# Moving the second layer's value tiles into the two normalisation gaps around a feed-forward, and dealing its rounding and low part out anew

## The chip, the cores and the metric

One Trainium2 chip, all 8 NeuronCores; the program is the same on each. Two cores share one of four sequences, each does one half of the heads and of the output columns. The metric is the device time in microseconds (us) of the slowest core; a smaller number is better. Engines: TensorE (PE) multiplies matrices, VectorE (DVE), ScalarE (ACT) and GpSimd (POOL) work elementwise, SyncE (SP) issues DMAs. Each runs its own queue in order, and semaphores tie them together.

## The reference, cut to what matters

Two layers of cross-attention with a gated residual, each followed by a feed-forward with a gated residual. The change touches the first feed-forward and the projections of the second attention:

```python
def ffn0(x):                       # after a layernorm of x
    hidden = x @ W1 + b1           # 512 x 1024 per sequence
    imag = w_imag * sin(theta + hidden * 0.1)
    q = hidden + (cos(theta) * w_real + sin(theta) * w_imag) * imag * 0.1
    return relu(q) @ W2 + b2
def xattn1(query, ctx):            # 16 heads of 16, softmax, then Wo
    Q, K, V = query @ Wq.T + bq, ctx @ Wk.T + bk, ctx @ Wv.T + bv
    ...
x = x + tanh(g_ffn[0]) * ffn0(layernorm(x))
x = x + tanh(g_xattn[1]) * xattn1(layernorm(x), ctx)
```

K and V of the second attention depend on the context alone, so they can be made at any time before it.

## The kernel before

Four blocks follow each other, with a meeting of all engines between two of them: attention of layer one (`attention_layer(k, a, 0)`), first feed-forward (`ffn_layer`), attention of layer two (`attention_layer(k, a, 1)`), and an expert layer. All tiles have 128 partitions; `NT` is 4 (token tiles), `KC` 2 (halves of the 256 features), `FT` 8 (tiles of 128 of the 1024 hidden features). 32-bit products that have to be exact are made of parts: a high part, and a low part that is the difference.

**First normalisation gap** (start of `ffn_layer`). VectorE and ScalarE normalise x. Meanwhile TensorE makes the first key block of layer two (`pe_unit(pe, 1, 0, ...)`, L161) and six filler matmuls (`fill`, L1569), which only keep it at work. When all four tiles are normalised it transposes them (L1108). ScalarE takes the high part of the transposed input (L1154), then the key block's two copies (L170, L171), loads the table of Sin (L1561) and begins the loop; VectorE takes the low part (L1200).

**The loop** runs over f = 0 to 7, and each step is a 128x512 tile. TensorE makes `hb` with six matmuls (L1118). ScalarE: `turns` (L1160), an angle as a number of turns. VectorE: `whole` (L1204) adds and subtracts ROUND (12582912.0), which rounds to whole turns; `frac` (L1207) is turns minus whole. ScalarE: `sine` of frac (L1167). VectorE: `mix` (L1215), hidden plus coefficient times sine, and `hid` (L1222), relu of it. ScalarE: the high part, relu into `hidp` (L1173). GpSimd: the low part, `hid` minus high (L1253). TensorE: y, twelve matmuls for each f (L1131), which begin after the sixth tile, since `hb` has HB = 6 banks. In the loop's iterations 8 and 9 TensorE also makes the four value tiles of layer two (`pe_values`, L297, and L300 for the bias), in two banks of `hb`; the second key block (L161) is made at f = 3. After the loop ScalarE copies the values three ways (L310, L313, L315) and GpSimd makes their rests (`rest_values`, L320). Before and within the loop GpSimd cuts the first key block in three parts (`cut_unit`, L177, L179, L181) and adds the output bias b2 to x (L1249). VectorE, after its loop, scales `mu` of the expert layer and splits it (L1226 to L1233). When y is done VectorE adds it to x (L1237) and takes statistics (L1241); TensorE runs twelve fillers.

**Second normalisation gap** (start of `attention_layer(k, a, 1)`). TensorE runs fourteen fillers (L655), then the transposes (L659); ScalarE normalises, makes the values' mid parts (`act_mid`, L325), and copies the first half of the transposed input, VectorE the second (L941). Then TensorE makes the two query blocks. GpSimd cuts the second key block, adds the gated bias bo to x (L1016), makes the values' low parts (`pool_low`, L329) and cuts the second query block. SyncE stores and loads the parts of the second key block, then those of the query blocks (L200, L212).

**Second attention.** For head c and key tile: scores (L594), exp (L746), remainders on VectorE or GpSimd (L875, L1051), values (L625 to L631), and maxima ahead of time (L579, L856). At every second head GpSimd negates a pair's maxima (`negate`, L1032 to L1040), TensorE turns them (`turn_neg`, L637) and they come back by DMA as two rows of the query stack. `Combine.add` (L358, L362) runs on GpSimd after each four heads.

## Time and profile before

| what | us |
| --- | --- |
| median of 3 runs (lowest to highest) | 318.37 (317.15 to 322.24) |
| the profiled execution, its own time | 315.67 |
| its span on the slowest core (core 6) | 313.9 |
| spans of the 8 cores | 299.7 to 313.9 |
| TensorE, VectorE, ScalarE, GpSimd busy on core 6 | 269.6, 216.7, 164.1, 145.5 |
| first feed-forward, from the meeting before it to the one behind it | 138.9 to 181.8 |

The profile is of one execution, and rows are of its slowest core; times count from the start of its span. A row of a timeline gives start, length, engine, line, operation, output<-input, shape and count; consecutive equal instructions are merged, their ends overlap, and a bracket tells how long the engine was idle before and who ended that.

### The profile page before, as it was taken

The numbers are of one execution on the slowest core, as the hardware profiler recorded it, in microseconds if no ns is written. First come the engines' busy times: TensorE is split into PE (matmuls) and PEld (weight loads), VectorE is DVE, ScalarE is ACT, GpSimd is POOL, SyncE is SP. The second block draws the span as 40 slices with busy tenths as digits, with TensorE's granted clock in tenths as the row PEclk, the third lists the DMA queues.
The fourth block names the chain that finished last, engine by engine and source line by source line (L and its number), as shares of the span: only waits on it lengthen the run. The fifth ranks groups of instructions, "written<-read, shape, count | busy, mean of one in ns | idle before, by whom it ended". The sixth has DMA issues, their size and how long they took to land. (4 is left out here: it accounts for less than half of the span.)

```text
span 313.9 us, 5467 instructions; the slowest of 8 cores (299.7 to 313.9 us)
## 1 busy us (share of the span) xinstructions
PE 269.6 (86%) x2002; PEld 174.2 (55%) x2002; DVE 216.7 (69%) x435; ACT 164.1 (52%) x325; POOL 145.5 (46%) x191
## 2 busy tenths in 40 slices
PE   0459779997799999978889989779999998999895
PEld 0224344464466667646576833225777775647595
DVE  3946856653668889984999955897777749574203
ACT  3206746655346667737775453336777766333510
POOL 0922524644199979704634776046474746100000
PEclk9968999999679999999999999966999978999978
DMA  6699427299445461102500036340000000500000
GB/s 137 176 133 252 166 59 145 50 129 225 108 121 144 136 183 34 35 0 72 129 2 0 2 110 157 123 112 3 5 1 3 3 1 3 208 13 0 0 2 33
DMA packets 18039, 25.22 MB, mean 80 GB/s; under 512 B 1847, under 2 KB 13148, under 8 KB 17884
## 3 DMA queue, kind: packets, MB, share of 16 engines
q1 hardware_dynamic: 17724, 24.77, 31.5%
q8 instruction: 16, 0.26, 0.4%
q10 hardware_dynamic: 288, 0.10, 0.1%
q14 instruction: 11, 0.09, 0.1%
HBM read 20.12 MB, written 4.69 MB: 79 GB/s over the span
## 5 line engine op out<-in xcount | busy, mean ns | idle before, releaser
L746 ACT ACTIVATE prob<-a_sb 128x512 f32<-128x512 f32 x128 | 75.6, 597 | 49.2 <-PE a_sb L601 27.6
L1051 POOL TENSOR_TENSOR remn<-prob 128x512 f16<-128x512 f32 x52 | 58.1, 1123 | 47.8 <-ACT prob L746 47.7
L594 PE MATMUL a_sb<-qs,ks 98*128 98x512 bf16 x128 | 52.6, 412 | 3.5 <-DMA qs<-a_negT 1.8
L851 DVE CUSTOM_DVE_ANT_0 a_mb<-a_mb,a_slabh 128x512 f32<-128x512 f32 x64 | 42.8, 713 | 12.0 <-issue 11.9
L579 PE MATMUL a_mb<-ks,qs 96*128 96x512 bf16 x128 | 41.7, 410 | 7.2 <-DVE a_mx L851 3.1
L856 DVE TENSOR_REDUCE a_mx<-a_mb 128x2 f32<-128x1024 f32 x32 | 38.5, 1220 | 11.7 <-PE a_mb L579 11.6
L875 DVE TENSOR_TENSOR remn<-prob 128x512 f16<-128x512 f32 x44 | 41.6, 965 | 4.6 <-ACT prob L746 4.6
L629 PE MATMUL a_ob<-v,prob 128*128 128x49 bf16 x384 | 33.9, 190 | 2.5 <-DVE remn L875 2.5
L599 PE MATMUL a_sb<-a_slabh,anti 128*128 128x256 f32 (+1 forms) x64 | 36.0, 563 | 0.0
L625 PEld LDWEIGHTS a_ob<-v,prob 128*128 128x128 f32 x256 | 35.2, 201 | 0.6
L629 PEld LDWEIGHTS a_ob<-v,prob 128*128 128x128 bf16 x384 | 29.0, 101 | 9.2 <-DVE remn L875 3.0
L631 PE MATMUL a_ob<-v,remn 128*128 128x33 bf16 x384 | 32.4, 182 | 0.0
L625 PE MATMUL a_ob<-v,prob 128*128 128x17 f32 x256 | 32.3, 259 | 0.0
L631 PEld LDWEIGHTS a_ob<-v,remn 128*128 128x128 f16 x384 | 25.7, 100 | 11.9 <-issue 4.6
L601 PE MATMUL a_sb<-a_slabl,antih 128*128 128x256 f16 (+1 forms) x64 | 23.3, 363 | 0.0
L579 PEld LDWEIGHTS a_mb<-ks,qs 96*128 96x128 bf16 x128 | 12.1, 102 | 18.4 <-DVE a_mx L856 4.4
L177 POOL TENSOR_TENSOR prob<-prob,part 128x512 f32<-128x512 f32 x5 | 5.8, 1158 | 29.5 <-ACT part L171 26.3
L594 PEld LDWEIGHTS a_sb<-qs,ks 98*128 98x128 bf16 x128 | 15.5, 122 | 6.8 <-ACT v L315 1.9
L1569 PE MATMUL a_mb<-identb 128*128 128x512 bf16 x33 | 9.0, 409 | 9.0 <-POOL identb L1005 8.1
L1253 POOL TENSOR_TENSOR ff_hidp<-remn,ff_hidp 128x512 fp32r<-128x512 f32 x8 | 10.6, 1326 | 11.5 <-DVE remn L1222 11.5
L601 PEld LDWEIGHTS a_sb<-a_slabl,antih 128*128 128x128 f16 x64 | 6.3, 99 | 14.6 <-issue 12.4
L1131 PE MATMUL ff_yb<-w2p,ff_hidp 128*128 128x256 f32 x96 | 12.4, 284 | 2.2 <-ACT part L171 1.2
(243 smaller groups left out, 494.3 us busy)
## 6 DMA issues: line engine op xcount, KB each, us to landing
a_slabh<-bias_high SPq DMA_DIRECT2D x16, 320.0 KB, 5.6
a_slabl<-bias_low SPq DMA_DIRECT2D x16, 160.0 KB, 8.1
a_work<-in_L_ffn_W SPq DMA_DIRECT2D x8, 256.0 KB, 5.8
wt<-in_L_w SPq DMA_DIRECT2D x7, 256.0 KB, 6.1
key_stacks<-part SPq DMA_DIRECT2D x3, 384.0 KB, 2.5
qs<-query_stacks SPq DMA_DIRECT2D x2, 576.0 KB, 6.5
ks<-key_stacks SPq DMA_DIRECT2D x2, 576.0 KB, 7.3
qs<-in_L_ffn_w SPq DMA_DIRECT2D x1, 1024.0 KB
```

The costliest lines, as they stand in the source:

```text
L579: mm = pe.matmul(mbank[step % 2][:, m, :], k.qs[0:KROWS, d, t * P:t * P + P], k.ks[0:KROWS, d, :], start=True, stop=True)
L594: mm = pe.matmul(sbank[n % 2][:, :], k.ks[0:KALL, d, kt * P:kt * P + P], k.qs[0:KALL, d, :], start=True, stop=True)
L599: pe.matmul(sbank[n % 2][:, 0:cols], k.anti[:, :], slabh[:, d % NSLAB, x0:x0 + cols].bitcast(F32R), start=False, stop=True, skip_group_che ...
L601: mm = pe.matmul(sbank[n % 2][:, 0:cols], k.antih[:, :], slabl[:, d % NSLAB, x0:x0 + cols], start=False, stop=True, skip_group_check=True)
L625: mm = pe.matmul(obank[buf][:, qt * 64:qt * 64 + 1 + DH], prob[:, buf, kt, qt * P:qt * P + P], k.v32[:, WHOLE[layer].index(kt), d, :], sta ...
L629: pe.matmul(obank[buf][:, qt * 64:qt * 64 + VW], hi(buf, kt, qt), k.v[:, kt, d, :], start=kt == 0 and qt == 0, stop=False, skip_group_chec ...
L631: mm = pe.matmul(obank[buf][:, qt * 64:qt * 64 + VLO], remn[:, buf, kt, qt * P:qt * P + P], k.v[:, kt, d, 0:VLO], start=False, stop=kt == ...
L746: act.activation(prob[:, d % 2, kt, :], sbank[n % 2][:, :], ACT.Exp).then_inc(exp_done, 1)
L851: ins = dve.tensor_tensor_reduce(out=mbank[step % 2][:, m, :], in0=mbank[step % 2][:, m, :], in1=back, scale=1.0, scalar=LOWEST, op0=ALU.a ...
L856: dve.tensor_reduce(mx[:, p % 2, d % 2, 2 * g:2 * g + 2], mbank[step % 2][:, :, :], AX.X, ALU.max)\
L875: dve.tensor_tensor(remn[:, d % 2, kt, :], prob[:, d % 2, kt, :], high[:, d % 2, kt, 1::2], ALU.subtract).then_inc(lo_dve, 1)
L1051: pool.tensor_tensor(remn[:, c % 2, kt, :], prob[:, c % 2, kt, :], high[:, c % 2, kt, 1::2], ALU.subtract).then_inc(lo_pool, 1)
```

## The change

- The four value tiles leave the loop. Two are made in the first gap, ahead of two fillers (four fewer), in bank 3 of `hb`; two in the second gap, in place of its fourteen fillers. Their full copies lie in the unused half of `sel`. ScalarE copies the first pair in round 0 and makes their mid parts in round 3; GpSimd makes their rests and low parts during the loop.
- Rounding: VectorE adds ROUND for f < 3, ScalarE (Identity with a bias column `magic`) for f >= 3; one fused VectorE step makes frac = (rounded - ROUND) - turns, and the sign goes into the sine's scale.
- The low part of the hidden tile moves from GpSimd to VectorE.
- The second key block's cut, stores and loads move from the second gap into the feed-forward; the order on GpSimd is first cut, rests, lows, second cut, bias b2.
- The scaling of `mu` moves ahead of the loop and into round 0, its split into the second gap. VectorE copies both halves of the transposed input there.
- The bias bo is added to x at head 5 of the second attention instead of the second gap.

```diff
@@ -282,10 +282,12 @@
 
     def vfull(self, layer, t):
         if layer:
-            return self.k.prob[:, 0, KC + t // 2, t % 2 * D:t % 2 * D + D]
+            return self.k.v_spare[:, t * D:(t + 1) * D]
         return self.k.v_home(0)[:, t * D:(t + 1) * D]
 
     def vrest(self, layer, t):
+        if layer and t < 2:
+            return self.k.prob[:, 0, KC, t * D:(t + 1) * D]
         if layer:
             return self.k.remn[:, 1].bitcast(F32).rearrange("p a (b d) -> p (a b) d", d=D)[:, t, :]
         return self.k.v_home(1)[:, t * D:(t + 1) * D]
...
-                    store_parts(1)
-                    for n in range(2):
-                        load_stacks(1, n)
...
-                    k.fill(pe, mbank[1][:, 1, :], 14)
+                    for t in range(NT // 2, NT):
+                        pr.pe_values(pe, layer, t, obank[1][:, t % 2 * D:t % 2 * D + D])
...
+                    pe.wait_ge(pr.v_high, (layer + 1) * NT)
...
-                if not biased:
-                    for t in range(NT):
-                        pr.act_mid(act, layer, t)
...
+                    pr.act_values(act, layer, 1, obank[1][:, :])
                     pr.act_unit(act, layer, KC, unit_bank[KC][:, :])
                     pr.act_unit(act, layer, KC + 1, unit_bank[KC + 1][:, :])
+                    for t in range(NT // 2, NT):
+                        pr.act_mid(act, layer, t)
...
-                dve.wait_ge(turned, (layer + 1) * KC)
-                dve.tensor_copy(hT[:, 1, :], mbank[0][:, 1, :]).then_inc(turn_taken, 1)
+                for c in range(1 if biased else 0, KC):
+                    dve.wait_ge(turned, layer * KC + c + 1)
+                    dve.tensor_copy(hT[:, c, :], mbank[0][:, c, :]).then_inc(turn_taken, 1)
+                if not biased:
+                    dve.wait_ge(k.mu_done, 1 + KC)
+                    dve.tensor_copy(k.mup[:, 0], k.mu[:, :, :]).then_inc(k.mu_done, 1)
+                    dve.wait_ge(k.mu_done, 2 + KC)
+                    dve.tensor_tensor(k.mup[:, 1], k.mu[:, :, :], k.mup[:, 0], ALU.subtract).then_inc(k.mu_done, 1)
...
-                    pr.cut_unit(pool, layer, 1)
-
-                    pool.wait_ge(normed, (norm0 + 1) * NT)
-                    for t in range(NT):
-                        pool.tensor_tensor(k.x[:, t, :], k.x[:, t, :], k.vectors[:, 0, :], ALU.add).then_inc(k.bo_added, 1)
+                    for t in range(NT // 2, NT):
+                        pr.rest_values(pool, layer, t)
...
-                for t in range(NT):
+                for t in range(0 if biased else NT // 2, NT):
...
+                    if not biased and c == 5:
+                        for t in range(NT):
+                            pool.tensor_tensor(k.x[:, t, :], k.x[:, t, :], k.vectors[:, 0, :], ALU.add).then_inc(k.bo_added, 1)
...
+                for n in range(3):
+                    pr.sp_part(sp, 1, 1, n)
+                for n in range(2):
+                    pr.sp_stacks(sp, 1, 1, n)
...
-                k.fill(pe, hb[1][:, :], 6)
+                pe.wait_ge(k.mu_bv_in, 32)
+                for t in range(NT // 2):
+                    pr.pe_values(pe, 1, t, hb[VALUE_BANK][:, t * D:t * D + D])
+                k.fill(pe, hb[1][:, :], 2)
...
+                            if f == VALUE_BANK and n == 0:
+                                pe.wait_ge(pr.v_high, NT + 2)
...
-                    if f in (FT, FT + 1):
-                        pe.wait_ge(mixed, f - HB + 1)
-                        pe.wait_ge(k.bv_in, 16)
-                        for t in range(2 * (f - FT), 2 * (f - FT) + 2):
-                            pr.pe_values(pe, 1, t, hb[f % HB][:, t % 2 * D:t % 2 * D + D])
...
+                        if f >= DVE_ROUNDS:
+                            act.wait_ge(turns_done, f + 1)
+                            act.activation(rounded[:, f % 2, :], turns[:, f % 2, :], ACT.Identity, bias=k.magic[:, 0:1])\
+                                .then_inc(rounded_act, 1)
+                    if f == 0:
+                        pr.act_values(act, 1, 0, hb[VALUE_BANK][:, :])
                     if f == KEYS_AT + 1:
                         pr.act_unit(act, 1, 1, key_bank[1])
+                    if f == KEYS_AT:
+                        for t in range(NT // 2):
+                            pr.act_mid(act, 1, t)
                     u = f - 1
                     if 0 <= u < FT:
                         act.wait_ge(frac_done, u + 1)
-                        act.activation(sine[:, u % 2, :], frac[:, u % 2, :], ACT.Sin, scale=SIN_SCALE).then_inc(sin_done, 1)
+                        act.activation(sine[:, u % 2, :], frac[:, u % 2, :], ACT.Sin, scale=-SIN_SCALE).then_inc(sin_done, 1)
...
-                for n in range(2):
-                    pr.act_values(act, 1, n, hb[(FT + n) % HB][:, :])
...
+                dve.wait_ge(k.mu_root, 1)
+                dve.reciprocal(k.murec[:, :], k.murec[:, :]).then_inc(k.mu_done, 1)
+                dve.wait_ge(k.mu_done, 1)
                 for f in range(FT + 2):
                     if f < FT:
-                        dve.wait_ge(turns_done, f + 1)
-                        dve.tensor_scalar(whole[:, f % 2, :], turns[:, f % 2, :], ROUND, ROUND,
-                                          ALU.add, ALU.subtract).then_inc(whole_done, 1)
-                        dve.wait_ge(whole_done, f + 1)
-                        dve.tensor_tensor(frac[:, f % 2, :], turns[:, f % 2, :], whole[:, f % 2, :],
-                                          ALU.subtract).then_inc(frac_done, 1)
+                        if f < DVE_ROUNDS:
+                            dve.wait_ge(turns_done, f + 1)
+                            dve.tensor_scalar(rounded[:, f % 2, :], turns[:, f % 2, :], ROUND, None, ALU.add)\
+                                .then_inc(rounded_dve, 1)
+                            dve.wait_ge(rounded_dve, f + 1)
+                        else:
+                            dve.wait_ge(rounded_act, f - DVE_ROUNDS + 1)
+                        if f >= 2:
+                            dve.wait_ge(sin_done, f - 1)
+                        dve.scalar_tensor_tensor(out=frac[:, f % 2, :], in0=rounded[:, f % 2, :], scalar=ROUND,
+                                                 in1=turns[:, f % 2, :], op0=ALU.subtract, op1=ALU.subtract)\
+                            .then_inc(frac_done, 1)
+                    if f == 0:
+                        for c in range(KC):
+                            dve.tensor_tensor(k.mu[:, c, :], k.mu[:, c, :], k.murec[:, :], ALU.mult).then_inc(k.mu_done, 1)
...
-                dve.wait_ge(k.mu_root, 1)
-                dve.reciprocal(k.murec[:, :], k.murec[:, :]).then_inc(mu_done, 1)
-                dve.wait_ge(mu_done, 1)
-                for c in range(KC):
-                    dve.tensor_tensor(k.mu[:, c, :], k.mu[:, c, :], k.murec[:, :], ALU.mult).then_inc(mu_done, 1)
-                dve.wait_ge(mu_done, 1 + KC)
-                dve.tensor_copy(k.mup[:, 0], k.mu[:, :, :]).then_inc(mu_done, 1)
-                dve.wait_ge(mu_done, 2 + KC)
-                dve.tensor_tensor(k.mup[:, 1], k.mu[:, :, :], k.mup[:, 0], ALU.subtract)
+                        dve.wait_ge(full_done, u + 1)
+                        dve.wait_ge(relu_done, u + 1)
+                        if u >= HR:
+                            dve.wait_ge(y_made, u - HR + 1)
+                        dve.tensor_tensor(hidp[:, 1, u % HR, :], hid[:, u % HR, :], hidp[:, 0, u % HR, :],
+                                          ALU.subtract).then_inc(low_done, 1)
...
                 pr.cut_unit(pool, 1, 0)
+                pool.wait_ge(turned, KC)
+                for t in range(NT // 2):
+                    pr.rest_values(pool, 1, t)
+                for t in range(NT // 2):
+                    pr.pool_low(pool, 1, t)
+                pr.cut_unit(pool, 1, 1)
                 pool.wait_ge(normed, (norm0 + 1) * NT)
                 for t in range(NT):
                     pool.tensor_tensor(k.x[:, t, :], k.x[:, t, :], k.vectors[:, 1, :], ALU.add).then_inc(b2_added, 1)
-                for f in range(FT):
-                    pool.wait_ge(relu_done, f + 1)
-                    pool.wait_ge(full_done, f + 1)
-                    pool.tensor_tensor(hidp[:, 1, f % HR, :], hid[:, f % HR, :], hidp[:, 0, f % HR, :],
-                                       ALU.subtract).then_inc(low_done, 1)
-                pool.wait_ge(low_done, FT)
-                for t in range(NT):
-                    pr.rest_values(pool, 1, t)
```

## Rows read from the trace of the kernel before

**Rows 1.** Timeline of TensorE, first normalisation gap: start us, us, engine, line, operation.

```profile
140.69 1.46 PE L1569 MATMUL ff_hb<-identb 128*128 128x512 bf16 x6
142.74 1.09 PE L1108 MATMUL ff_hb<-const,prob 128*128 128x128 f32 x8 [0.60 <-ACT prob L1150]
```

**Rows 2.** Timeline of ScalarE, first steps of the loop.

```profile
147.10 1.25 ACT L1160 ACTIVATE prob<-ff_hb,phase 128x512 f32<-128x512 f32 x2
```

**Rows 3.** Timeline of VectorE, a round of the loop.

```profile
158.55 1.67 DVE L1207 TENSOR_TENSOR ff_frac<-prob,ff_whole 128x512 f32<-128x512 f32 x1
160.14 0.73 DVE L1215 SCALAR_TENSOR_TENSOR ff_mix<-ff_sine,coef,ff_hb 128x512 f32<-128x512 f32 x1
160.80 0.48 DVE L1222 TENSOR_SCALAR remn<-ff_mix,const 128x512 f32<-128x512 f32 x1
161.19 0.42 DVE L1204 TENSOR_SCALAR ff_whole<-prob 128x512 f32<-128x512 f32 x1
```

**Rows 4.** Timeline of VectorE, first rounds of the loop.

```profile
147.81 1.37 DVE L1204 TENSOR_SCALAR ff_whole<-prob 128x512 f32<-128x512 f32 x1 [2.45 <-ACT prob L1160]
...
152.25 0.73 DVE L1215 SCALAR_TENSOR_TENSOR ff_mix<-ff_sine,coef,ff_hb 128x512 f32<-128x512 f32 x1
...
153.35 0.69 DVE L1207 TENSOR_TENSOR ff_frac<-prob,ff_whole 128x512 f32<-128x512 f32 x1
```

**Rows 5.** Timeline of GpSimd in the feed-forward.

```profile
148.85 4.08 POOL L1249 TENSOR_TENSOR x<-x,vectors 128x256 f32<-128x256 f32 x4
...
158.33 1.34 POOL L1253 TENSOR_TENSOR ff_hidp<-remn,ff_hidp 128x512 fp32r<-128x512 f32 x1 [1.75 <-DVE remn L1222]
...
172.34 2.66 POOL L1253 TENSOR_TENSOR ff_hidp<-remn,ff_hidp 128x512 fp32r<-128x512 f32 x2 [0.43 <-DVE remn L1222]
```

**Rows 6.** Timeline of ScalarE, a round of the loop.

```profile
160.25 0.63 ACT L1167 ACTIVATE ff_sine<-ff_frac 128x512 f32<-128x512 f32 x1 [1.13 <-DVE ff_frac L1207]
160.91 0.72 ACT L1173 ACTIVATE ff_hidp<-ff_mix,const 128x512 fp32r<-128x512 f32 x1
```

**Rows 7.** Timeline of TensorE, end of the feed-forward and second gap.

```profile
164.32 1.02 PE L297 MATMUL ff_hb<-wt,ctxT 128*128 128x256 f32 x4
...
167.59 1.66 PE L1131 MATMUL ff_yb<-w2p,ff_hidp 128*128 128x256 f32 x12
...
172.35 5.87 PE L1131 MATMUL ff_yb<-w2p,ff_hidp 128*128 128x256 f32 x48
...
181.78 3.18 PE L1569 MATMUL a_mb<-identb 128*128 128x512 bf16 x14 [0.95 <-PEq L1093]
185.18 1.09 PE L659 MATMUL a_mb<-const,a_work 128*128 128x128 f32 x8 [0.23 <-DVE a_work L925]
```

**Rows 8.** Timeline of ScalarE, the values' copies behind the loop.

```profile
172.04 0.58 ACT L310 ACTIVATE prob<-ff_hb 128x512 f32<-128x512 f32 x1
...
173.28 0.61 ACT L310 ACTIVATE prob<-ff_hb 128x512 f32<-128x512 f32 x1
```

**Rows 9.** Timeline of GpSimd, second gap.

```profile
187.96 2.54 POOL L329 TENSOR_TENSOR v<-remn,v 128x256 bf16<-128x256 f32 x4
192.15 1.16 POOL L177 TENSOR_TENSOR prob<-prob,part 128x512 f32<-128x512 f32 x1 [1.65 <-ACT part L171]
```

**Rows 10.** Timeline of SyncE's DMA queue, second gap.

```profile
201.03 1.62 SPq L200 DMA_DIRECT2D query_stacks<-part  x3
```

**Rows 11.** Timeline of GpSimd, heads 5 and 6 of the second attention.

```profile
228.25 0.75 POOL L358 TENSOR_TENSOR co_small<-oraw 128x256 f32<-128x256 f32 x1
...
230.79 0.20 POOL L1040 TENSOR_TENSOR a_neg<-a_negf,a_neg 128x8 bf16<-128x8 f32 x1
```

**Rows 12.** Timeline of TensorE, head 7 of the second attention.

```profile
232.67 0.22 PE L637 MATMUL a_ob<-identb,a_neg 128*16 128x128 bf16 x1
```

**Rows 13.** Slices of core 6: slice, busy by engine, granted clock, DMA share, GB/s.

```profile
78.00:80.00 2.00, 0.00 (x0) 0.00 (x0) 1.27 (x4) 1.64 (x4) 0.00 (x0) 1.00 0.58 218
80.00:82.00 2.00, 1.77 (x13) 1.05 (x13) 2.00 (x10) 0.22 (x1) 0.00 (x0) 0.55 0.08 15
```

More of the change, by code:

```diff
@@ L306, in act_values @@
         if layer:
-            full = self.k.prob[:, 0, KC + n, :]
+            full = self.k.v_spare[:, n * S:(n + 1) * S]
         else:
@@ L396, in attention_layer @@
         x_in, ctx_in, w0_in = [s(f"x{i}") for i in range(2)], s("ctx"), [s(f"w{n}") for n in range(3)]
-        const_in, ident_in, keys_in, mu_in, ones_done, keys_done, stats, bias_scaled, bv_added = map(
-            s, ("const", "ident", "keysin", "mu", "ones", "keys", "stats", "biasscaled", "bvadded"))
+        const_in, ident_in, keys_in, ones_done, keys_done, stats, bias_scaled, bv_added = map(
+            s, ("const", "ident", "keysin", "ones", "keys", "stats", "biasscaled", "bvadded"))
         ext_cut, ext_stored = map(s, ("extcut", "extstored"))
@@ L1069, in ffn_layer @@
     norm0 = 1
-    stats0, turned, taken, x_low, mu_done, full_done = map(s, ("stats0", "turned", "taken", "xlow", "mu", "full"))
-    h_made, turns_done, whole_done, frac_done, sin_done, mixed, relu_done, low_done = map(
-        s, ("hmade", "turns", "whole", "frac", "sin", "mixed", "relu", "low"))
+    turned, taken, x_low, full_done = map(s, ("turned", "taken", "xlow", "full"))
+    h_made, turns_done, rounded_act, rounded_dve, frac_done, sin_done, mixed, relu_done, low_done = map(
+        s, ("hmade", "turns", "roundedact", "roundeddve", "frac", "sin", "mixed", "relu", "low"))
     y_made, y_taken, b2_added, stats = map(s, ("ymade", "ytaken", "b2added", "stats"))
@@ L1075, in ffn_layer @@
     KEYS_AT = 3
+    VALUE_BANK = 3
+    DVE_ROUNDS = 3
     HR = 4
@@ L1085, in ffn_layer @@
         turns = k.prob[:, 1, KC:KC + 2, :]
-        whole, frac, sine, mix = (sb(n, [P, 2, S]) for n in ("whole", "frac", "sine", "mix"))
+        rounded, frac, sine, mix = (sb(n, [P, 2, S]) for n in ("rounded", "frac", "sine", "mix"))
         hidp = sb("hidp", [P, 2, HR, S], F32R)
@@ L1182, in _ @@
                 for t in range(NT):
[L1183 to L1184 removed]
+                    dve.bn_stats(k.st[:, t, :], k.x[:, t, :]).then_inc(stats, 1)
+                dve.wait_ge(stats, NT)
                 for t in range(NT):
```

19 lines of the change are left out of this document (10 added, 9 removed).

## The prediction

> **What bounds the kernel now.** The change sits in the first feed-forward, in the two normalisation gaps around it and in the attention after it, so I read those stretches engine by engine in order of time. In the first gap TensorE makes one key block and six filler matmuls, and then sits idle for 0.60 us until ScalarE's last normalised tile is there; the transposes begin at 142.74 [rows 1]. From there the chain is transposes, split of the transposed input, the key block's copies, the Sin table, and the first `turns` on ScalarE at 147.10 [rows 2]. The loop of eight rounds then belongs to VectorE: it never rests between steps, and one round takes 3.06 us (from `frac` at 158.55 to the next rounding at 161.19, and that rounding's own 0.42) [rows 3]. More than half of that is `frac`, 1.67 us for a step which takes 0.69 us when GpSimd rests [rows 3, 4]; GpSimd's low part starts 0.22 us before it and lasts 1.34 us [rows 5]. ScalarE has room: its sine waits 1.13 us for `frac` in a round [rows 6]. At the end, however, the loop does not belong to VectorE. The last two low parts end at 175.00 [rows 5], but TensorE comes out of the value tiles of layer two only at 172.35 and then runs four y steps without a pause to 178.22 [rows 7]. Without the value tiles the last y step could have ended about 1.6 us after 175.00. In the second gap the transposes start at 185.18, 0.23 us after the fillers, on VectorE's word [rows 7].
>
> **The change part by part.** All times are of the profiled execution (315.67 us, its span 313.9); I carry the difference over to the median of the runs shown, 318.37, which lies 2.7 above it.
>
> First gap. Two value tiles take the place of four fillers. Two tiles cost 3.27 us (164.32 to 167.59 [rows 7]), a filler 0.22 (14 start to end in 3.18 [rows 7]). TensorE starts them where the fillers started, 140.69; values to 143.96, two fillers to 144.39. The normalised tiles have then been waiting since about 142.7, so the transposes move from 142.74 to 144.39: **+1.65 us**, and nothing between there and the loop is slack, so the first `turns` starts at 148.75. Ends: +1.4 if the tiles pipeline into the fillers, +1.9 if both fillers end in full. The wait on the weights' and bias' DMAs is free, they were issued in the attention before. All four value tiles leave the loop, 2 x 3.27 = 6.5 us of TensorE; then nothing of TensorE stands between the low parts and the y steps.
>
> ScalarE in the loop. It gets the first values' three copies in round 0 (1.24 us from the first to the next set [rows 8]), five roundings, two short mid parts (half as wide; 0.4 each as an estimate from the 0.58 row), and the key copies that it had before. A rounding reads SBUF with a bias column, as relu does, 0.72 us long and, by sine's 0.66 from start to start [rows 6], about 0.68 apart. Sum: eight turns at 0.62 (two in 1.25 [rows 2]), five roundings 3.4, eight sines at 0.66, eight relus at 0.65, values 1.24, mid 0.8, keys 1.3 (estimate from two copies like relu): 22.2 us, from 148.75 to 170.95 if it never waited.
>
> The Trainium skill, "ScalarE: Activation LUTs", section "Rules for kernel authors", says that additions and relu belong on VectorE and not on ScalarE. By the single step the rows agree, 0.42 on VectorE against about 0.7; by that rule the five roundings left on VectorE would add 5 x 0.42 = 2.1 us to the engine that here is the longer one, so the trace goes against it for this loop.
>
> VectorE in the loop. Starts lie apart: `mix` 0.66, `hid` 0.39 [rows 3], `frac` 0.62 (0.69 long less the 0.07 by which the mix row's length exceeds its distance [rows 3, 4]); the fused subtraction of the new `frac` also reads two SBUF tensors, as does the low part, so both at 0.62. Per round 2.29, against 3.06 before. Eight rounds 18.3, three roundings 1.3, two multiplications of `mu` of half width 0.8 (estimate from the 0.69 row): 20.4 us. From 149.45 (first `turns` done) this ends at 169.9 if GpSimd never gets in the way. The reciprocal goes into VectorE's idle 2.45 us before the first rounding [rows 4], which the same delay moves along; the copies of `mu` that used to follow the loop lay beside TensorE's y steps, so their leaving gains nothing.
>
> Collisions with GpSimd. The low parts leave GpSimd (eight of 1.34), but the work that stays moves into the loop's middle: the end of the first cut (1.16), two rests, two lows and the four additions of the second bias (eight of about 0.64, [rows 9]), and a second cut of three steps, 3.1: 9.6 us. What a microsecond of it costs VectorE has two rows. At the start of the loop, two roundings and two `frac` take 4.44 us (147.81 to 152.25 [rows 4]) instead of 2.1, a loss of 2.3 against some 3.9 us of GpSimd work (cut end and four additions, [rows 5]): 0.6. In a round 0.97 is lost (1.59 from `frac` to `mix`, less 0.62 [rows 3]) against 1.34: 0.72. So 5.8 to 6.9 us, and the last low part ends at 175.7 to 176.8; I take 176.2. The other bound is no loss at all, ScalarE's 170.95 plus one low part, 171.7. The last two low parts lie 1.0 apart and a y step takes 1.45 (four in 5.87 with the tail [rows 7]), so the last y step ends 2.05 after the last low part: **178.3, against 178.22: +0.1**, between -4.5 (no loss) and +0.7. The gap's 1.65 and the earlier end cancel.
>
> Waits added: `h` of round 3 waits for the first values' copies (done at about 150.7, 1.24 and a last step's tail behind the first `turns`; TensorE has three hidden tiles to make until it gets there, but behind this wait stand all its later matmuls); mid parts wait on GpSimd's rests, with sine and relu behind them; both free by my times, at most 0.5 each.
>
> Second gap. Two value tiles (3.27) replace fourteen fillers (3.18), and GpSimd's cut and the output bias no longer disturb VectorE's normalisation, so TensorE sets the start: 185.05 instead of 185.18, **-0.1**. VectorE now copies both halves; the second half is the later one either way. The remaining values' copies and the Exp table fit ahead of the query blocks. Of the queues passed: GpSimd's two lows now stand before the second query block's cut, which began at 192.15 and now begins about 1.7 later [rows 9], but SyncE fetches its result at 201.03 only [rows 10]; SyncE's three stores and two loads of the key block fall into the feed-forward, where its queue is empty. Zero, or 1 us if a store slips.
>
> Second attention. The four additions of the output bias (four of about 0.69, 2.76; in the gap four lows of the same width took 2.54 [rows 9]) go into GpSimd's queue at head 5, ahead of the combine at 228.25 and the negated maxima that end at 230.99 [rows 11]. TensorE takes these maxima at 232.67 [rows 12], so the slack is 1.7 us: with 2.76 more they end at 233.75, and behind it in TensorE's order stand the scores of that head. TensorE is busy throughout there, so this is lost: **+1.1 us**, between 0 (if the additions overlap an idle spell I don't see) and 1.6 (one collision with VectorE's remainder).
>
> Sum: +0.1 - 0.1 + 1.1 = **+1.1, that is 319.5**, with its own range from 317.5 to 321.
>
> **The rivals.** *No collisions (faster).* If GpSimd's steps fit into ScalarE's shares of the round, the feed-forward ends up to 4.5 earlier; with 4.0 and the stall, -2.9: 315.5. For it: VectorE's `mix` was 0.73 long with GpSimd busy (152.25) and with GpSimd idle (160.14) [rows 3, 4]. Against it: `frac`, `hid` and the low part are 1.6 of 2.3 us.
>
> *The clock falls in the loop (slower).* With the value tiles gone TensorE waits for low parts; where the second cut and the additions slow VectorE, two waits of some 2 us appear between y steps. In this execution a slice of 2 us without any TensorE work was followed by one at a granted clock of 0.55, so the level of 1.2 GHz for most of it [rows 13]; in the loop of before it never stood idle that long. It decides where a wait in the loop grows as long as the one in that row: y steps then take 2.9 instead of 1.45, more than VectorE's 2.3 to 2.4 a round, so the tail piles up: the last step's extra 1.45 and three times 0.5, +3.0: 322.5. The Trainium skill, "TensorE: Matmul & The Clock Gate", section "HAM oscillation — how this bites in real kernels", describes waits between bursts of matmuls as what lets the clock go down.
>
> *The rounding makes ScalarE the bound (no gain, somewhat slower).* If ScalarE's 22.2 us and VectorE's smaller loss of 5.8 add up instead of lying beside each other, because every sine waits for a stretched `frac`, ScalarE ends at 176.75, the low part at 177.4, the last y step at 179.4: 320.6. Against it: sine alone had 1.13 us to spare in each round [rows 6], and the losses fall on `hid` and low too, for which ScalarE doesn't wait at once. The Trainium skill's rule on ScalarE's additions, named above, points this way.
>
> **How the numbers follow.** Forecast 0.50, no collisions 0.25, clock 0.17, ScalarE 0.08. The range has to reach both the faster case (315.5, to 314.6 with its bound) and the clock case (322.5, with some spread): 314.7 to 323.2. A change of 2% is 6.4 us, about what can be told from no change here. Faster needs 312.0, beyond every bound unless a fall of the clock later also goes away: 0.04. Slower needs 324.7: the clock case with its stall doubled, 0.06. The rest, 0.90, lies within.
>
> **What would show it.** First transposes 1.65 later after the key block; `frac` back at about 0.7 in rounds with GpSimd idle and a round of 2.3 to 2.5; GpSimd busy without a break across the middle rounds and `frac`, `hid` and low stretched there; the last y step at the same distance from the gap as before, within 1 us; the turn at head 7 waiting about 1 us for GpSimd. Wrong would be: no delay of the transposes, a loop that ends 3 us earlier, or a granted clock below 1.00 between the key block and the last y step.

## The result: slower, by a clock that fell behind a short wait

Before: 317.76 us median (317.03 to 322.24, 4 runs). After: **335.06 us** (330.86 to 344.55, 4 runs). The ratio is 1.0466, 95% interval 1.0343 to 1.0588: slower, and outside the range that was given. Times below are medians with the lowest and the highest; in some executions the cores of one die ran at a lower clock throughout, ratios leave these out, and where medians lie apart the lowest times are the ones to compare.

The profiled execution of after took 344.55 us, its span 342.8. Its page shows where to look: TensorE is busy for 21 us more than before (269.6), and its granted clock (tenths, 40 slices) has a valley in slices 29 to 34, which lie in the second attention.

```profile
span 342.8 us, 5437 instructions; the slowest of 8 cores (321.2 to 342.8 us)
...
PE 290.8 (85%) x1984; PEld 189.1 (55%) x1984; DVE 214.8 (63%) x439; ACT 167.1 (49%) x329; POOL 135.4 (39%) x184
...
PEclk9999999997896799899989999599555556999878
```

**The stage that the change edits** comes first. TensorE's timeline on that slowest core, core 4, from the first key block to the second gap's transposes; these answer to [rows 1, 7]:

```profile
146.29 1.95 PE L161 MATMUL ff_yb<-ctxT,wt 128*128 128x512 f32 x4 [0.30 <-PEq L495]
...
151.79 1.04 PE L1125 MATMUL ff_hb<-const,prob 128*128 128x128 f32 x8
...
168.71 2.05 PE L1150 MATMUL ff_yb<-w2p,ff_hidp 128*128 128x256 f32 x12 [3.06 <-issue]
...
181.01 4.85 PE L1150 MATMUL ff_yb<-w2p,ff_hidp 128*128 128x256 f32 x36 [0.71 <-DVE ff_hidp L1261]
...
192.76 1.09 PE L659 MATMUL a_mb<-const,a_work 128*128 128x128 f32 x8
```

The code ahead of 146.29 is the same in both kernels, and still that key block began at 138.89 on the slowest core of before: the cores of one execution spread by 14 us there in before and by 18 us in after. So I measure from the first key block's start on each core. Before, all eight cores agree: transposes at 3.85, last y step ends at 39.3, second gap's transposes at 46.3. After, seven of eight agree: 5.50, 39.57 and 46.47; the eighth is 0.3 later throughout. From the first key block to the second gap's transposes the edits cost 0.17 us in all.

**The second attention** holds the rest. TensorE's timeline of after, core 4, the turns at heads 5, 7, 9, 11 and 13, answering to [rows 12] (a turn is TensorE's transpose of a pair's negated maxima):

```profile
232.58 0.22 PE L636 MATMUL a_ob<-identb,a_neg 128*16 128x128 bf16 x1
...
241.67 0.27 PE L636 MATMUL a_ob<-identb,a_neg 128*16 128x128 bf16 x1 [1.26 <-POOL a_neg L1045]
...
242.27 1.73 PE L624 MATMUL a_ob<-v,prob 128*128 128x17 f32 x8
...
256.04 0.28 PE L636 MATMUL a_ob<-identb,a_neg 128*16 128x128 bf16 x1
270.38 0.28 PE L636 MATMUL a_ob<-identb,a_neg 128*16 128x128 bf16 x1
282.17 0.28 PE L636 MATMUL a_ob<-identb,a_neg 128*16 128x128 bf16 x1
```

The same turns of before, core 6, beside the one in [rows 12]:

```profile
224.91 0.22 PE L637 MATMUL a_ob<-identb,a_neg 128*16 128x128 bf16 x1
...
240.45 0.22 PE L637 MATMUL a_ob<-identb,a_neg 128*16 128x128 bf16 x1
248.21 0.22 PE L637 MATMUL a_ob<-identb,a_neg 128*16 128x128 bf16 x1
254.89 0.28 PE L637 MATMUL a_ob<-identb,a_neg 128*16 128x128 bf16 x1
```

From turn to turn: before 7.76, 7.78, 7.76, 6.68 us; after 9.09, 14.37, 14.34, 11.79. The first distance holds the wait, +1.33. The other three hold no wait, and are 18.3 us longer together. All eight cores wait 1.24 to 1.26 us there and lose 16 to 18 us behind it. GpSimd's timeline, core 4, answering to [rows 11], shows what the turn waits for: the moved additions, and the maxima behind them.

```profile
235.92 3.23 POOL L1065 TENSOR_TENSOR x<-x,vectors 128x256 f32<-128x256 f32 x4
...
241.32 0.20 POOL L1045 TENSOR_TENSOR a_neg<-a_negf,a_neg 128x8 bf16<-128x8 f32 x1
```

Core 4 in stretches of 4 us (busy time of TensorE, weight loads, VectorE, ScalarE, GpSimd; then the granted clock):

```profile
236.00:240.00 4.00, 4.00 (x43) 3.08 (x41) 3.31 (x4) 2.74 (x6) 3.92 (x6) 1.00 0.00 0
240.00:244.00 4.00, 2.74 (x21) 2.33 (x19) 1.58 (x2) 1.35 (x3) 3.27 (x6) 0.68 0.00 1
244.00:248.00 4.00, 4.00 (x23) 2.72 (x21) 1.22 (x1) 1.42 (x3) 1.64 (x4) 0.50 0.01 2
...
280.00:284.00 4.00, 4.00 (x27) 3.46 (x25) 2.08 (x3) 2.06 (x6) 0.24 (x1) 0.50 0.00 0
...
288.00:292.00 4.00, 3.33 (x63) 2.27 (x59) 4.00 (x6) 3.81 (x9) 2.98 (x3) 0.85 0.02 4
```

Ahead of the wait the clock is 1.00 (2.4 GHz), behind it 0.50 (1.2 GHz), and it stays there for more than 40 us although TensorE is busy all of the time: 43 matmuls fit in 4 us before the wait, 23 after. Eight value matmuls of 17 columns take 1.73 us (242.27) where the kernel before needed 0.96. It returns only when the heads with these narrow matmuls are over (the last eight begin at 282.78).

A smaller part lies behind the attention: from the merge's first matmul to the end, before takes 44.8 to 44.9 us on every core, after 46.4 to 46.5 on six of eight, with one more short spell at a low clock there (0.58 at 320 to 324 on core 4). In e1 below seven cores are back at 44.8 to 44.9, but so are three of the four cores of e9 whose clock fell in the attention, so the cause of this part stays open.

### The profile page after: what moved, and what is told of

It reads as the page before. It is cut to its first block and busy times, and to the rows that moved or that the text cites. A ratio compares the mean times of both kernels' runs of the same rounds, so it can differ in the third digit from the quotient of the medians.

```text
span 342.8 us, 5437 instructions; the slowest of 8 cores (321.2 to 342.8 us)
## 1 busy us (share of the span) xinstructions
PE 290.8 (85%) x1984; PEld 189.1 (55%) x1984; DVE 214.8 (63%) x439; ACT 167.1 (49%) x329; POOL 135.4 (39%) x184
## 5 line engine op out<-in xcount | busy, mean ns | idle before, releaser
L593 PE MATMUL a_sb<-qs,ks 98*128 98x512 bf16 x128 | 58.5, 458 | 3.2 <-DMA qs<-a_negT 1.6
L578 PE MATMUL a_mb<-ks,qs 96*128 96x512 bf16 x128 | 45.9, 447 | 11.8 <-DVE a_mx L852 7.5
L624 PEld LDWEIGHTS a_ob<-v,prob 128*128 128x128 f32 x256 | 46.4, 257 | 1.4
L624 PE MATMUL a_ob<-v,prob 128*128 128x17 f32 x256 | 42.2, 302 | 0.0
L628 PE MATMUL a_ob<-v,prob 128*128 128x49 bf16 x384 | 35.5, 194 | 2.8 <-DVE remn L876 2.8
L628 PEld LDWEIGHTS a_ob<-v,prob 128*128 128x128 bf16 x384 | 30.3, 105 | 10.9 <-issue 4.2
L630 PEld LDWEIGHTS a_ob<-v,remn 128*128 128x128 f16 x384 | 27.1, 103 | 14.1 <-issue 8.3
L593 PEld LDWEIGHTS a_sb<-qs,ks 98*128 98x128 bf16 x128 | 17.2, 135 | 6.6 <-ACT v L317 1.9
L1150 PE MATMUL ff_yb<-w2p,ff_hidp 128*128 128x256 f32 x96 | 12.9, 290 | 5.0 <-issue 3.1
L1150 PEld LDWEIGHTS ff_yb<-w2p,ff_hidp 128*128 128x128 f32 x96 | 12.1, 194 | 6.2 <-issue 3.5
L846 DVE MEMSET a_tick<- 128x1 f32 x32 | 1.9, 59 | 21.2 <-DMA a_slabl<-bias_low 17.5
```

The costliest lines, as they stand in the source:

```text
L578: mm = pe.matmul(mbank[step % 2][:, m, :], k.qs[0:KROWS, d, t * P:t * P + P], k.ks[0:KROWS, d, :], start=True, stop=True)
L593: mm = pe.matmul(sbank[n % 2][:, :], k.ks[0:KALL, d, kt * P:kt * P + P], k.qs[0:KALL, d, :], start=True, stop=True)
L624: mm = pe.matmul(obank[buf][:, qt * 64:qt * 64 + 1 + DH], prob[:, buf, kt, qt * P:qt * P + P], k.v32[:, WHOLE[layer].index(kt), d, :], sta ...
L628: pe.matmul(obank[buf][:, qt * 64:qt * 64 + VW], hi(buf, kt, qt), k.v[:, kt, d, :], start=kt == 0 and qt == 0, stop=False, skip_group_chec ...
L630: mm = pe.matmul(obank[buf][:, qt * 64:qt * 64 + VLO], remn[:, buf, kt, qt * P:qt * P + P], k.v[:, kt, d, 0:VLO], start=False, stop=kt == ...
```

## Experiments

**Theory:** the loss is one edit, the output bias' additions at head 5; their wait lets the clock fall, and the narrow heads keep it down. **Rivals:** the loss comes from the feed-forward's edits and only shows later (then moving the additions alone would be cheap); or it is the wait and GpSimd's queue themselves (then hiding the wait from the clock would change nothing). The kernel before, on the chip of the runs e1 to e7 and e9, took 315.45 us (313.33 to 321.6, 7 runs).

**e1_bo_back:** after, the additions back in the second gap.

```
+    pool.wait_ge(normed, (norm0 + 1) * NT)
+    for t in range(NT):
+        pool.tensor_tensor(k.x[:, t, :], k.x[:, t, :], k.vectors[:, 0, :], ALU.add).then_inc(k.bo_added, 1)
     for t in range(NT // 2, NT):
         pr.rest_values(pool, layer, t)
...
-    if not biased and c == 5:
-        for t in range(NT):
-            pool.tensor_tensor(k.x[:, t, :], k.x[:, t, :], k.vectors[:, 0, :], ALU.add).then_inc(k.bo_added, 1)
```

> The changed kernel with one part undone: the four additions of the output bias stand in the second normalisation gap again, as before. Theory (the additions at head 5 delay the negated maxima, TensorE waits 1.25 us for them at head 7, its clock falls to 1.2 GHz and stays there to the end of the heads with 17-column matmuls): no wait at head 7, granted clock 1.00 from about head 2 to head 11, time within 2% of the kernel before, 316 to 321 us. Rival (the new feed-forward carries the loss, by its own waits and its clock): it stays above 328 us, and the clock still falls in the second attention.

319.84 us (313.43 to 321.73, 4 runs); the lowest is within 0.1 us of that of before. The turn at head 7 doesn't wait, the clock stays at 1.00 from there to beyond the turn at head 11 on every core, and the second gap stands at 46.42 to 46.51 on five cores with the additions in it. The loss is gone with this one part.

**e2_bo_only:** the kernel before, with the additions at head 5 as its only edit: e1's diff turned round, in the code of before.

```
+    if not biased and c == 5:
+        for t in range(NT):
+            pool.tensor_tensor(k.x[:, t, :], k.x[:, t, :], k.vectors[:, 0, :], ALU.add).then_inc(k.bo_added, 1)
```

> The kernel before with that one part alone: the four additions go from the second gap to head 5. Theory: the wait at head 7 of 1.1 to 1.3 us appears on every core, the clock falls right behind it and comes back at head 12, and nearly the whole loss is here: 330 to 338 us. Rival (the feed-forward carries the loss): 317 to 321 us.

340.69 us (337.69 to 345.69, 4 runs), ratio 1.0776 (1.0695 to 1.0856). Every core waits 1.25 or 1.26 us and falls to 0.50. TensorE and stretches of core 6, with the feed-forward of before:

```profile
228.53 0.22 PE L637 MATMUL a_ob<-identb,a_neg 128*16 128x128 bf16 x1 [1.26 <-POOL a_neg L1037]
```

```profile
222.00:226.00 4.00, 4.00 (x44) 3.23 (x43) 3.35 (x5) 2.86 (x6) 4.00 (x6) 1.00 0.00 0
226.00:230.00 4.00, 2.73 (x27) 2.07 (x27) 2.24 (x3) 1.76 (x4) 3.67 (x8) 1.00 0.00 0
...
250.00:254.00 4.00, 4.00 (x24) 2.79 (x24) 1.58 (x3) 1.42 (x3) 1.04 (x1) 0.50 0.00 0
```

The first rival falls: this one edit loses no less than the whole change.

**e3_bo_late:** after, the additions at head 14.

```
-    if not biased and c == 5:
+    if not biased and c == 14:
```

> The changed kernel with the four additions at head 14, behind the last pair of negated maxima. Theory: no wait for GpSimd in the second attention, clock held, 315 to 320 us. Rival (it is the additions' load on GpSimd in that attention, not whom they delay; or the feed-forward): 325 us or more.

321.07 us (315.38 to 347.49, 5 runs). The turn at head 7 doesn't wait, and the clock holds to beyond the turn at head 11 on every core. What this place costs instead comes out in e12.

**e4_filled:** after, with TensorE kept at work right ahead of head 7's turn, during the wait; the products go into columns of a bank that nothing reads.

```
+    if not biased and c == 7:
+        for _ in range(24):
+            pe.matmul(obank[1][:, 384:512], k.identb[:, :], k.identb[:, :], start=False, stop=True,
+                      skip_group_check=True)
```

> The changed kernel, additions still at head 5, with 24 filler matmuls of 128 columns in TensorE's queue right ahead of the turn at head 7, into columns of a bank that nobody reads. They take about the 1.3 us of the wait. Theory (not the wait's 1.25 us costs the time, but the clock that falls behind it): clock held through heads 7 to 11, 317 to 323 us. Rival A (the wait itself and what queues behind it costs the time): 330 us or more, as the change. Rival B (fillers don't hold the clock): the clock still falls, 330 us or more.

320.19 us (318.58 to 322.63, 4 runs), ratio 1.0222 (1.0125 to 1.0319). TensorE of core 1:

```profile
221.25 0.22 PE L636 MATMUL a_ob<-identb,a_neg 128*16 128x128 bf16 x1
...
228.92 1.50 PE L731 MATMUL a_ob<-identb 128*128 128x128 bf16 x24
230.35 0.22 PE L636 MATMUL a_ob<-identb,a_neg 128*16 128x128 bf16 x1
...
238.13 0.22 PE L636 MATMUL a_ob<-identb,a_neg 128*16 128x128 bf16 x1
245.90 0.22 PE L636 MATMUL a_ob<-identb,a_neg 128*16 128x128 bf16 x1
252.36 0.22 PE L636 MATMUL a_ob<-identb,a_neg 128*16 128x128 bf16 x1
```

The additions are still late, and the turn comes as late as in after (9.10 us behind the one before it, there 9.09). But TensorE did not stand still, and the next distances are 7.78, 7.77 and 6.46. This parts the cost: about 1.3 us is the delay, the other 16 to 18 are the clock. The second rival falls.

**e5_bo_nine:** the kernel before, with the additions at head 9.

```
-    if not biased and c == 5:
+    if not biased and c == 9:
```

(against e2)

> The kernel before with the four additions of the output bias at head 9 instead of head 5; head 9 has a combine too, so the negated maxima for head 11 come late in the same way. Theory (the wait starts a fall of the clock, and it lasts until the heads with 17-column matmuls end at head 12): the wait of 1.25 us shows at head 11, the clock falls behind it and comes back some 4 to 8 us later, and the loss is about a quarter of the one at head 5: 318 to 324 us. Rival (a fall lasts 40 us of its own, or the additions cost in proportion to nothing but themselves): still low at the end of the attention, 330 us or more; or no fall at all, 316 to 318 us.

322.91 us (1 run). The wait is the same 1.25 us, now at head 11 on all cores; the clock falls behind it, stays at 0.50 for some 17 us (20 on one core) and is back a few microseconds behind the last narrow matmul. That spell is longer than expected; the time lies within.

**e6_refill:** e2 with 48 such fillers in one burst at head 8, behind the fall.

```
+    if not biased and c == 8 and j == 0:
+        for _ in range(48):
+            pe.matmul(obank[0][:, 384:512], k.identb[:, :], k.identb[:, :], start=False, stop=True,
+                      skip_group_check=True)
```

> The kernel before with the additions at head 5 and 48 filler matmuls of 128 columns in one burst at head 8, a head behind the wait, some 5 us at 1.2 GHz. Theory (it is the sparse matmuls of the heads that keep a clock down which has fallen): dense work brings the clock back to 1.00 during or right behind the burst, and it then holds through heads 9 to 11 as it does in the kernel before: 322 to 328 us. Rival (once down it stays down whatever TensorE does until the next stage): clock 0.50 to head 12, 340 to 346 us.

328.6 us (324.89 to 329.92, 3 runs): half of the loss comes back; the expected band just missed at the top. Stretches of core 6, where the burst runs from 229.15 for 4.11 us:

```profile
224.00:228.00 4.00, 4.00 (x24) 2.79 (x24) 1.22 (x1) 1.42 (x3) 1.63 (x4) 0.50 0.02 4
228.00:232.00 4.00, 4.00 (x40) 3.44 (x39) 1.82 (x2) 0.60 (x1) 0.00 (x0) 0.52 0.00 0
232.00:236.00 4.00, 4.00 (x52) 3.58 (x50) 1.03 (x1) 1.96 (x4) 0.73 (x1) 1.00 0.00 0
236.00:240.00 4.00, 4.00 (x43) 3.13 (x43) 2.43 (x3) 2.87 (x7) 2.06 (x3) 1.00 0.01 1
```

The engine is busy in all four, and only the dense burst lifts the clock. In the narrow heads it then holds, as it did before the wait: up to the turn at head 11 they neither lose the clock by themselves nor win it back. Their very end is another matter: on cores 4 to 6 of the kernel before it falls 6 us behind that turn, without any wait (core 6 has TensorE busy for 3.00 of 3.00 us from 251 to 254 at 1.00, and again from 254 to 257 at 0.55).

**e9_three:** after, three of the four additions at head 5, the last at head 14.

```
-    if not biased and c == 5:
-        for t in range(NT):
+    if not biased and c in (5, 14):
+        for t in (range(3) if c == 5 else range(3, NT)):
```

> The changed kernel with three of the four additions at head 5 and the fourth at head 14. The wait at head 7 should shrink from 1.25 us by one addition, 0.7 to 0.8, to about 0.5 us. Theory as far as it goes: a wait so short is like the 0.6 to 0.9 us waits that the kernel before survives: clock held, 316 to 322 us. Rival (any wait there starts the fall): clock down from head 7 to head 12, above 330 us.

339.8 us (335.7 and 343.9). The wait is 0.56 to 0.57 us on every core, and it splits them: the clock held on cores 0 to 3 and fell on cores 4 to 7. Turns of TensorE on core 0, then on core 5:

```profile
222.14 0.22 PE L636 MATMUL a_ob<-identb,a_neg 128*16 128x128 bf16 x1 [0.57 <-POOL a_neg L1045]
...
229.91 0.22 PE L636 MATMUL a_ob<-identb,a_neg 128*16 128x128 bf16 x1
```

```profile
222.75 0.22 PE L636 MATMUL a_ob<-identb,a_neg 128*16 128x128 bf16 x1 [0.56 <-POOL a_neg L1045]
...
234.46 0.28 PE L636 MATMUL a_ob<-identb,a_neg 128*16 128x128 bf16 x1
```

I had expected it to hold. In this run those four are one die, but the other run, of which only mean clocks are on record (0.93 to 0.95 on cores 0, 6 and 7, 0.79 to 0.90 on the rest), does not split that way. Why two equal waits end differently, these runs don't settle.

The next ones go after the feed-forward, where the change's gain in the loop was eaten by GpSimd; distances are from the first key block, as above.

**e7_b2_first:** e3, with the second bias' four additions ahead of the first cut instead of behind the second.

```
+    pool.wait_ge(normed, (norm0 + 1) * NT)
+    for t in range(NT):
+        pool.tensor_tensor(k.x[:, t, :], k.x[:, t, :], k.vectors[:, 1, :], ALU.add).then_inc(b2_added, 1)
     pr.cut_unit(pool, 1, 0)
...
     pr.cut_unit(pool, 1, 1)
-    pool.wait_ge(normed, (norm0 + 1) * NT)
-    for t in range(NT):
-        pool.tensor_tensor(k.x[:, t, :], k.x[:, t, :], k.vectors[:, 1, :], ALU.add).then_inc(b2_added, 1)
```

> The changed kernel with the output bias at head 14, and with the feed-forward's own bias additions on GpSimd moved from the loop's middle to right behind the normalisation, where GpSimd is idle. By the collision price of the prediction (0.6 to 0.72 us of VectorE for each us of GpSimd, 2.8 us of it): last low part 1.7 to 2.0 us earlier, at 35.5 to 35.9 us from the start of the first key block instead of 37.55, last y step at 37.6 to 37.9 instead of 39.57, transposes of the second gap at 44.5 to 44.8 instead of 46.47. Rival (ScalarE bounds the loop, the additions are covered): no change, 46.3 to 46.5.

318.19 us (1 run). Last y step 38.03, second gap 44.93: 1.5 us earlier than e3's, a little less than expected. So the four additions, 3.92 us on GpSimd late in the loop (172.32 on core 4 of after), cost VectorE 1.5 there.

**e8_cut_back:** e7, with the second key block's cut, its stores and loads back in the second gap.

```
+    store_parts(1)
+    for n in range(2):
+        load_stacks(1, n)
...
+    pr.cut_unit(pool, layer, 1)
...
-    pr.cut_unit(pool, 1, 1)
```

> As the run with the feed-forward's bias first, and the second key block's cut with its stores and loads back in the second gap. Another 3.1 us of GpSimd leave the loop; by the price just measured (1.5 us for 2.8) and the prediction's upper one (0.72) the last low part comes 1.7 to 2.2 us earlier, 33.8 to 34.3 from the first key block, the second gap's transposes at 42.7 to 43.3 instead of 44.93. Rival (the cut was covered in the loop, or it delays the second gap as before): 44.5 or later.

321.14 us (1 run). Second gap 44.04 to 44.17 on five cores, 0.9 earlier, half of what was expected.

**e10_loop_values:** e7, with the first pair of value tiles made in the loop, behind the seventh hidden tile, their copies moved to match, the second cut behind the first, and all six fillers back in the first gap.

```
-    for t in range(NT // 2):
-        pr.pe_values(pe, 1, t, hb[VALUE_BANK][:, t * D:t * D + D])
-    k.fill(pe, hb[1][:, :], 2)
+    k.fill(pe, hb[1][:, :], 6)
...
+    if f == HB:
+        pe.wait_ge(mixed, VALUE_BANK + 1)
+        for t in range(NT // 2):
+            pr.pe_values(pe, 1, t, hb[VALUE_BANK][:, t * D:t * D + D])
```

> As the run with the feed-forward's bias first, and the first pair of value tiles not in the first gap (six fillers again) but on TensorE behind the seventh hidden tile, where it waits for the first low part; copies and mid parts correspondingly later. Theory (the first gap has no room for two value tiles, the loop has): transposes back at 3.85, second gap's transposes 1.65 us earlier, 43.2 to 43.5 instead of 44.93. Rival (in the loop the tiles delay the y steps by as much): 44.9.

321.18 us (317.88 to 354.3, 3 runs). Transposes at 3.85 as before, second gap at 42.5 on six cores: 2.4 us earlier than e7 for the 1.65 of the first gap. The second cut moved too, so where the other 0.8 us come from is not shown.

**e11_both:** e10 with e8's diff on top.

> All three: bias first, second cut in the second gap, first value pair behind the seventh hidden tile; output bias at head 14. If the gains add, the second gap's transposes stand at 41.0 to 41.8 from the first key block, against 46.30 in the kernel before, and the kernel is 4 to 5 us faster than before, 310 to 312 us where before is 315.5. Rival (ScalarE's queue, 22 us for the loop, becomes the bound, or the second gap gives part back): 43 or later, 313 to 316 us.

317.07 us (312.37 to 348.94, 14 runs) against 318.41 (314.24 to 325.17, 17 runs) of the kernel before on the same chip; ratio 0.995 (0.9886 to 1.0013): no difference. The second gap stands at 42.48 on core 3 (142.10 to 184.58), no better than e10: the two gains don't add. The trace shows what stands in the way. On core 3 ScalarE works from 154.86 to 172.74 without a break, and VectorE now waits for its sine, 0.43 and 1.09 us (in e10 only 0.43): with GpSimd's work out of the loop, ScalarE has become its longer engine. And of the 3.8 us by which the stage is shorter than before, hardly any arrives. The trace has it: from the last 17-column matmul to the first matmul of the merge behind the attention, before takes 11.8 to 12.8 us on its eight cores, e11 14.9 to 15.4, and e3 14.8 to 15.4. At head 14 GpSimd's additions, 4.31 us long, stand ahead of its last remainder:

```profile
259.24 4.31 POOL L1069 TENSOR_TENSOR x<-x,vectors 128x256 f32<-128x256 f32 x4
263.50 1.49 POOL L1060 TENSOR_TENSOR remn<-prob 128x512 f16<-128x512 f32 x1
```

TensorE waits for it and for VectorE's (whose steps are slowed meanwhile), and its clock in this stretch is 0.50 (core 6 of before has its spell at 0.50 behind it by then, and 1.00 from 262 to its merge at 269.05):

```profile
261.88 0.22 PE L631 MATMUL a_ob<-v,prob 128*128 128x49 bf16 x1 [1.31 <-DVE remn L879]
...
265.05 0.22 PE L631 MATMUL a_ob<-v,prob 128*128 128x49 bf16 x1 [1.56 <-POOL remn L1060]
```

```profile
262.00:265.00 3.00, 0.81 (x16) 0.57 (x15) 3.00 (x3) 0.34 (x1) 2.99 (x3) 0.50 0.00 0
```

**e12_bo_in_gap:** e10, with the output bias' additions in the second gap, by e1's diff.

> The kernel with the value pair in the loop and the second bias first, and the four additions of the output bias put back into the second gap instead of head 14. Theory: at head 14 the additions (4.31 us on GpSimd) hold its last remainder, TensorE waits 1.3, 0.7 and 1.6 us there and its clock falls, so that the merge behind the attention starts 14.9 to 15.4 us after the last 17-column matmul instead of 11.8 to 12.8 as in the kernel before; that ate the stage's gain. Then here the second gap's transposes stand at 42.5 us after the first key block as with the additions at head 14, the merge starts 11.6 to 12.8 us after the last 17-column matmul, no turn of the attention waits for GpSimd, and the whole is 2.5 to 4.5 us faster than the kernel before (ratio 0.986 to 0.992). Rival 1, the late merge has another cause (the feed-forward's edits): it still starts about 15 us after, and the ratio stays at 0.995 to 1.0. Rival 2, the additions collide with the normalisation now that the stage is shorter: second gap at 43.5 or later, gain under 2 us.

316.22 us (307.7 to 318.88, 6 runs) against 319.12 (309.77 to 328.52, 11 runs) on the same chip: 0.9% less in the medians, without an interval. TensorE of core 3:

```profile
142.97 2.25 PE L161 MATMUL ff_yb<-ctxT,wt 128*128 128x512 f32 x4 [0.30 <-PEq L495]
...
185.53 1.09 PE L659 MATMUL a_mb<-const,a_work 128*128 128x128 f32 x8
...
254.66 0.96 PE L624 MATMUL a_ob<-v,prob 128*128 128x17 f32 x8
...
267.86 1.06 PE L1353 MATMUL m_bank<-const,co_out 128*128 128x128 f32 x8 [0.30 <-PEq L495]
```

The second gap stays at 42.5 (42.56 here; two cores of the profiled run have 44.3 and 44.4) and the merge starts 11.6 to 12.9 us behind the last narrow matmul (12.24 here), so the late merge was the additions' place. The span averaged over all cores and executions is 305.5 us against 309.3 of the kernel before: 3.8 less, where single executions of either scatter by 2 us, so the stage's 3.8 us arrive as far as six runs can tell. Against its own comparison it is the fastest version tried, though with six runs a gain under 1% of the slowest core is not secured.

## Why the prediction was wrong

**First gap: right.** +1.65 was predicted and measured (5.50 against 3.85), and it was passed on: the first `turns` starts 9.80 behind the key block, 8.21 before [rows 2].

**The loop: right in its sum.** VectorE's timeline of core 4, first a round beside GpSimd's work, then one with GpSimd at rest; these answer to [rows 3]:

```profile
171.25 1.65 DVE L1236 SCALAR_TENSOR_TENSOR ff_frac<-ff_rounded,prob 128x512 f32<-128x512 f32 x1
...
174.52 1.11 DVE L1261 TENSOR_TENSOR ff_hidp<-remn,ff_hidp 128x512 fp32r<-128x512 f32 x1
...
178.49 0.68 DVE L1236 SCALAR_TENSOR_TENSOR ff_frac<-ff_rounded,prob 128x512 f32<-128x512 f32 x1
...
180.26 0.69 DVE L1261 TENSOR_TENSOR ff_hidp<-remn,ff_hidp 128x512 fp32r<-128x512 f32 x1
```

The free round is 2.38 us from start to start (2.29 predicted); beside GpSimd `frac` takes 1.65 and the low part 1.11. (The GpSimd work that I summed to 9.6 us adds up to 9.4, which moves the end by 0.1.) The last low part ends 37.57 behind the key block (predicted 176.2, that is 37.3), the last y step 39.57 (39.4). The rival without collisions did not come about. ScalarE was closer to being the bound than I allowed: its sine waits about 1 us for `frac` only in the rounds at either end (161.66 and 179.21), and between 161.66 and 176.00 it has no more rest than VectorE, which waits for a sine once (0.56 us at 169.16). The Trainium skill's rule on ScalarE's additions ("ScalarE: Activation LUTs", "Rules for kernel authors") points the same way. What it would give is not shown, as no run puts the five roundings back on VectorE.

**Second gap: right.** Predicted -0.1; from the last y step's end to the transposes it is 6.96 us before and 6.90 after (core 4). The stage as a whole was predicted at 0.0 and came to +0.17.

**Head 7: the place and the wait right, the price wrong.** The failed step is "TensorE is busy throughout there, so this is lost: +1.1 us", with 1.6 as its upper bound. The wait is 1.25 us and the delay 1.33. But I priced it as a delay alone, where it is also an idle spell of TensorE in a stretch that can't win the clock back: 16 to 18 us more. That TensorE is busy without a break there was taken as the reason for the small price, and it was the wrong lesson. Heads 2 to 11 of before have no such wait in the trace, so nothing there shows what one would do, but heads 0 and 1 of the same attention have. The clock line of before's page, and two rows of TensorE on core 6:

```profile
PEclk9968999999679999999999999966999978999978
```

```profile
204.55 0.59 PE L579 MATMUL a_mb<-ks,qs 96*128 96x512 bf16 x2 [0.61 <-DVE a_mx L856]
...
206.85 1.03 PE L579 MATMUL a_mb<-ks,qs 96*128 96x512 bf16 x2 [1.49 <-DVE a_mx L856]
```

Slices 27 and 28 (204.0 to 219.7) stand at 0.6: at these waits the clock falls, and two maxima matmuls take 1.03 us instead of 0.59. It stays down for 7 to 14 us and is back before the first narrow matmuls, on all eight cores. So waits of the size that I forecast had cost the clock in this very attention, and a fall belonged in the sum. What before could not show is that in the narrow heads it would last to their end. (The waits of 0.6 to 0.9 us that I took for harmless ahead of e9 stand in the same place.)

**The clock rival had the mechanism, and put it in the wrong place at the wrong size.** It looked for waits of some 2 us in the loop, as long as the one in [rows 13]. The loop did get one of 3.06 us (168.71 above), and behind it core 4 was granted 0.72 and 0.86 for two stretches of 4 us, which I had named as a sign against me; but dense y and hidden matmuls followed, the clock was back at 1.00 by 176, and the last y step came on time. A wait of less than half that length cost 16 to 18 us in the heads. The Trainium skill ("TensorE: Matmul & The Clock Gate", "A second HAM failure mode: psum-queue depth-cycling") says that frequent small idle spells between groups of matmuls are enough to send the clock down. By it the 1.25 us at head 7 belonged among the rivals. The trace agrees that a short idle spell can be enough, on eight cores of eight; but the case that the Trainium skill tells of has frequent spells and a clock that comes and goes, while here there was one spell, and the clock stayed down under a TensorE that is 100% busy.

## What to carry to other kernels

Price a new wait of TensorE by what runs behind it, not by its length: ahead of this loop's dense matmuls a fall was over by 176, within two stretches of 4 us, and the last y step came on time; ahead of a long stretch of narrow ones it halved the clock until that stretch ended. Where work must go into another engine's queue in such a stretch, put it where no turn or remainder waits behind it (here the normalisation gap, which took the additions for nothing), or keep TensorE at work through the wait. When a stage gets shorter and the total doesn't, measure the distances between fixed points on every core, stage by stage: that found both the stall and the late merge, where totals with 14 us of spread between cores could not.

## Not expected of the hardware

- A busy TensorE at 1.2 GHz can stay there: 40 us and more at 100% busy with narrow matmuls, on every core in after and e2. A burst of 48 matmuls of 128 columns (4.11 us, begun at that clock) lifted it, and the same narrow heads then held 2.4 GHz.
- A busy TensorE can also lose the clock without a wait: cores 4 to 6 of before, 6 us behind the turn at head 11.
- 24 fillers, 1.50 us, in the place of the wait kept it from falling.
- Waits of 0.56 and 0.57 us let it fall on four cores and not on the other four.
- GpSimd's additions cost VectorE by where they stand: four of them 1.5 us late in the loop, nothing that shows ahead of the loop or in the second gap.
